# State factors begin with three chunks' cosines; text rows on ScalarE; chunks 4 and 6 summed by GpSimd, out of order; up scale at the ninth row tile

## The edit

The text rows are normalised by ScalarE (scale and bias; GpSimd makes the bias) in place of VectorE. VectorE's factors begin with the cosines of chunks 0 to 2, as soon as the cosine table is there, and their sines follow; the copy of the identity goes behind the factors. Only chunks 4 and 6 are summed by GpSimd, and TensorE takes the chunks in the order 0, 1, 2, 3, 5, 4, 7, 6. The gate total is asked for two chunks later on VectorE. On ScalarE the sum over the third up piece and a load of the exponential's table go behind the copies of the rows; the fourth piece's sum is cut into four parts that stand where parts of the down sum stood, and four of those move into the loop of exponentials, at units 6, 8, 11 and 13. The up total and scale move from behind the row normalisation to row tiles 7 and 8 of the maxima loop.

```diff
@@ -44,6 +44,7 @@
 GT = GRP * SEQ // 128
 GU = 5
 UNITS = 2 * GU
+UP_TOTAL = 8
 ALL = PAIRS * UNITS
 LAG = 10
 
@@ -67,8 +68,8 @@
 DOWN_ORDER = (1, 2, 0, 3)
 ABS_PARTS = 4
 
-ABS_EARLY = 5
-ABS_AT = (2, 3, 4)
+ABS_EARLY = 1
+ABS_AT = (2, 3, 4, 6, 8, 11, 13)
 ABS_BY_ACT = ABS_EARLY + len(ABS_AT)
 ABS_BY_DVE = (14, 16, 18, 20, 22, 24, 26, 28)
 UP_AHEAD = 3
@@ -80,8 +81,11 @@
 B_AT = [NB // 2 - 1 - k for k in range(NB // 2)] + [NB // 2 + k for k in range(NB // 2)]
 Q_AT = [NQ // 2 - 1 - k for k in range(NQ // 2)] + [NQ // 2 + k for k in range(NQ // 2)]
 TURNS = [NB * NQ * p + NB * NQ // 2 for p in range(NP)] + [NB * k + NB // 2 for k in range(NQ // 2)]
-SUMMED = (3, 4, 5, 6)
-KERNEL_BANKS = (4, 4, 4, 4, 5, 5, 5, 6)
+SUMMED = (4, 6)
+CHUNK_ORDER = (0, 1, 2, 3, 5, 4, 7, 6)
+FIRST_COSINES = 3
+UP_SUMS = 7
+KERNEL_BANKS = (4, 4, 4, 4, 5, 5, 6, 3)
 RING = 4
 WORK = 16330
 KEY_BLOCKS = ((0, 1, 2), (3, 4), (5,))
@@ -155,6 +159,7 @@
         rs = sb("rstd", [128, 3])
         mh = sb("minus_half", [128, 1])
         mone = sb("minus_one", [128, 1])
+        text_bias = sb("text_bias", [128, 1])
         acc = sb("abs_sums", [128, 3, ABS_PARTS * PIECES])
         tot = sb("abs_totals", [128, 3])
         ws = sb("weight_scales", [128, 3])
@@ -265,7 +270,7 @@
         s_x, s_s, s_k, s_kc, s_kd, s_tr, s_h0 = sem("input_products"), sem("state_factors_cos"), sem("kernel_in_psum"), sem("kernel_copied_act"), sem("kernel_copied_dve"), sem("rows_transposed"), sem("rows_copied")
         s_ib = sem("identity_rounded")
         s_abs, s_tot, s_pt, s_ws, s_w1, s_w2, s_up = sem("abs_sums"), sem("abs_totals_of_partitions"), sem("abs_totals"), sem("weight_scales"), [sem(f"{n}_rounded") for n in ("gate", "up", "down")], sem("weights_quantised"), sem("up_rounded_pool")
-        s_mv, s_ve, s_rs = sem("variances"), sem("variances_offset"), sem("rstds")
+        s_mv, s_ve, s_rs, s_tb = sem("variances"), sem("variances_offset"), sem("rstds"), sem("text_bias_made")
         s_xbt, s_xb, s_xp, s_xT = sem("text_normalised"), sem("rows_normalised"), sem("normalised_transposed"), sem("transposed_copied")
         s_pj, s_q1, s_r1, s_q2, s_q3 = sem("projected"), sem("parts1"), sem("rests1"), sem("parts2"), sem("parts3")
         s_vp, s_v, s_on, s_pad = sem("values_projected"), sem("values_copied"), sem("ones_set"), sem("shift_ones_set")
@@ -441,7 +446,7 @@
                 for c in range(FC):
                     ins = tr(bank[7][:, 128 * c:128 * c + 128], xbt[:, 128 * c:128 * c + 128], ident)
                 ins.then_inc(s_xp, 1)
-                for k in range(CHUNKS):
+                for k in CHUNK_ORDER:
                     pe.wait_ge(s_t, k + 1)
                     if k in SUMMED:
                         pe.wait_ge(s_ss, SUMMED.index(k) + 1)
@@ -455,11 +460,11 @@
                                 ins = mm(kernel_bank(k)[NA * j:NA * j + NA, i, :], SF[k % RING][u][:, i, NA * j:NA * j + NA], T[:, HJ * (CH * k + i) + j, :],
                                          start=(u == 0), stop=(u == terms - 1))
                     ins.then_inc(s_k, 1)
-                    if k == CHUNKS - 4:
+                    if k == 4:
 
                         pe.wait_ge(s_xT, 1)
                         total(0, 1, bank[TOTALS])
-                pe.wait_ge(s_kc, 2)
+                pe.wait_ge(s_kc, 3)
                 pe.wait_ge(s_kd, 1)
                 for b in range(NB):
                     ins = tr(HT[:, b // 4, b % 4, :], KC[:, b, :], ident[0:HJ * NA, 0:HJ * NA])
@@ -491,8 +496,6 @@
                     ins = tr(bank[7][:, 64 * c:64 * c + 64], xb[0:64, 1, 128 * c:128 * c + 128], ident[0:64, 0:64])
                 ins.then_inc(s_xp, 1)
                 project(3, TEXT)
-                pe.wait_ge(s_ws, 1)
-                total(1, 2, bank[6])
                 pe.wait_ge(s_xT, 3)
                 project(0, STATE).then_inc(s_pj, 1)
                 project(1, STATE).then_inc(s_pj, 1)
@@ -509,7 +512,6 @@
                     n, matrices = (0, spread_k) if kind == "k" else (1, spread_q)
                     if i == 0:
                         pe.wait_ge(s_sel, 16)
-                        pe.wait_ge(s_ws, 2)
                     pe.wait_ge(s_q3, n + 1)
                     if i >= 2:
                         wait_spread(pe, i - 2)
@@ -642,6 +644,8 @@
                         scores(n, 0)
                     if r < ALL:
                         rows(r)
+                    if r == UP_TOTAL:
+                        total(1, 2, bank[OX][:, SEQ:])
                     if 0 <= n < ALL:
                         scores(n, 1)
                     for i in SPREAD_AT.get(r, ()):
@@ -657,6 +661,7 @@
                     if VALUES_AT <= r < VALUES_AT + 3:
                         if r == VALUES_AT:
 
+                            pe.wait_ge(s_ws, 2)
                             pe.wait_ge(s_nm, 2)
                             wait_spread(pe, len(SPREAD) - 1)
                         ins = project_values(r - VALUES_AT)
@@ -832,19 +837,30 @@
                 A(by_step(tw)[:, 0:NB // 2, :], ft, ACT.Sin, scale=-PART, bias=cst[:, SBI:SBI + 1])
                 A(by_step(tw)[:, NB // 2 + 1:, :], ft[:, 0:NB // 2 - 1, :], ACT.Sin, scale=cst[:, SSC:SSC + 1], bias=cst[:, SBI:SBI + 1]).then_inc(s_ts, 1)
 
+                act.wait_ge(s_txt, 16)
+                act.wait_ge(s_tb, 1)
+                A(xbt, TX[:], ACT.Identity, scale=rs[:, 0:1], bias=text_bias[:]).then_inc(s_xbt, 1)
+
                 def abs_sum(m, r, junk):
 
                     slot = 4 * m + r
                     act.wait_ge(s_raw[slot], 16)
                     if m == 1 and r:
-                        act.wait_ge(s_abs, (1, PIECES + 1, PIECES + 3)[r - 1])
+                        act.wait_ge(s_abs, (1, PIECES + 1)[r - 1])
                     A(junk, raw_slot[slot], ACT.Abs, accum_out=acc[:, m, r:r + 1]).then_inc(s_abs, 1)
+
+                def up_abs_part(i):
+
+                    cut = slice(HID // 4 * i, HID // 4 * i + HID // 4)
+                    act.wait_ge(s_raw[7], 16)
+                    act.wait_ge(s_abs, PIECES + 3)
+                    A(q_piece[2][3][:, cut], raw_slot[7][:, cut], ACT.Abs, accum_out=acc[:, 1, 3 + i:4 + i]).then_inc(s_abs, 1)
 
                 def down_abs_sum(k):
 
                     cut, piece = down_part(k)
                     act.wait_ge(s_raw[piece], 32)
-                    act.wait_ge(s_abs, 2 * PIECES + max(k - ABS_PARTS + 1, 0))
+                    act.wait_ge(s_abs, PIECES + UP_SUMS + max(k - ABS_PARTS + 1, 0))
                     A(q_piece[2][3][:, cut], raw_slot[piece][:, cut], ACT.Abs, accum_out=acc[:, 2, k:k + 1]).then_inc(s_abs, 1)
 
                 def down_abs_sums(k):
@@ -861,17 +877,19 @@
                     abs_sum(0, r, q_piece[0][r])
 
                 act.wait_ge(s_xp, 1)
+                act.wait_ge(s_a2, 1)
                 v = bank[7].rearrange("p (c t) -> p c t", c=FC)
                 nc.scalar.copy(xT[:, :, NH:SEQ], v)
                 nc.scalar.copy(xT[:, :, SEQ:], v[:, :, 64:128]).then_inc(s_xT, 1)
                 act.wait_ge(s_bd, 2)
                 abs_sum(1, 0, q_piece[2][3])
                 abs_sum(1, 1, q_piece[0][0])
-                abs_sum(1, 2, q_piece[2][3])
                 act.wait_ge(s_k, 4)
                 copy_kernel(nc.scalar.copy, 0, 4).then_inc(s_kc, 1)
-                act.wait_ge(s_k, CHUNKS - 1)
-                copy_kernel(nc.scalar.copy, 4, 3).then_inc(s_kc, 1)
+                act.wait_ge(s_k, 6)
+                copy_kernel(nc.scalar.copy, 4, 2).then_inc(s_kc, 1)
+                act.wait_ge(s_k, 7)
+                copy_kernel(nc.scalar.copy, 7, 1).then_inc(s_kc, 1)
                 round_weights(0, 0)
 
                 def rows_out(b0, n):
@@ -883,10 +901,10 @@
                     nc.scalar.copy(dst(slice(64, 128), 0), src(1)).then_inc(s_h0, 1)
                     nc.scalar.copy(dst(slice(0, 64), 1), src(2)).then_inc(s_h0, 1)
 
-                A(sc[0][:, SPARE:SPARE + 1], mh[:], ACT.Exp)
                 rows_out(0, 2)
                 rows_out(2, 1)
-                abs_sum(1, 3, q_piece[2][3])
+                abs_sum(1, 2, q_piece[2][3])
+                A(sc[0][:, SPARE:SPARE + 1], mh[:], ACT.Exp)
 
                 act.wait_ge(s_xp, 2)
                 nc.scalar.copy(xT[:, :, 0:128], bank[XBANK].rearrange("p (c t) -> p c t", c=FC)).then_inc(s_xT, 1)
@@ -920,18 +938,18 @@
                 part2(2)
                 for i in (3, 4, 5):
                     copy_spread(i)
-                down_abs_sum(0)
+                up_abs_part(0)
                 part1(3)
                 copy_spread(6)
                 part2(3)
                 for i in (7, 8):
                     copy_spread(i)
-                down_abs_sum(1)
+                up_abs_part(1)
                 copy_spread(9)
-                down_abs_sum(2)
-                down_abs_sum(3)
+                up_abs_part(2)
+                up_abs_part(3)
                 part1(4)
-                down_abs_sum(4)
+                down_abs_sum(0)
```

(30 more changed lines are left out.)

## The program it belongs to

```python
# h: 192 rows of 512, K[h, l] = 2 Re( sum_n C[h,n] * exp(dtA[h,n] * l) )
K = 2.0 * jnp.einsum('chn,hnl->chl', C * (jnp.exp(dtA) - 1.0) / A, jnp.exp(dtA[:, :, None] * ell)).real
h = jnp.concatenate([K, txt], axis=1)                    # 320 rows x 512
h = h + attention(layernorm(h), Wq, Wk, Wv, Wo, bo)      # 32 heads of 16, 8 key heads

def _quant_weight(w):
    scale = jnp.mean(jnp.abs(w)) + 1e-5                  # one scale for the whole matrix
    return jnp.clip(jnp.round(w / scale), -1.0, 1.0), scale
# feed forward on layernorm(h), 512 -> 2048 -> 512, rows quantised to 8 bits:
h = h + qlinear(silu(qlinear(x, w_gate)) * qlinear(x, w_up), w_down)
```

## Where the time went without the edit

| | before |
|---|---|
| time, median of 3 runs | 181.1 us (180.73 to 181.26) |
| the profiled execution's own time | 181.07 us |
| its span, slowest core | 178.9 us (176.9 to 178.9 over the cores) |
| VectorE busy | 125.0 us |
| ScalarE busy | 120.9 us |
| GpSimd busy | 81.2 us |
| TensorE busy | 134.5 us |
| chain that ended last, by engine | PE 51%, DVE 26%, ACT 6%, issue 6%, POOL 5%, DMA 3% |

### Profiler output for the unedited kernel

The page is one execution under the profiler, slowest core; times in us unless marked ns, Lnnn a source line. Parts: engine busy times, 40 slices in busy tenths (PEclk is TensorE's granted clock), DMA queues, the critical chain, the costliest instruction groups (busy, mean ns, idle before and its releaser), DMA issues.

```text
span 178.8 us, 3614 instructions; the slowest of 8 cores (176.9 to 178.9 us)
## 1 busy us (share of the span) xinstructions
PE 134.5 (75%) x1400; PEld 77.3 (43%) x1400; DVE 125.0 (70%) x257; ACT 120.9 (68%) x236; POOL 81.2 (45%) x80
## 2 busy tenths in 40 slices
PE   0002100686898979789999998999998999899992
PEld 0002100576787957458334433434334434345542
DVE  1799999999374367995799979742004847889661
ACT  2899999999486266666775765775664146776540
POOL 2002059999963400897408967996000432322000
PEclk9999999999999999969999999999999999999999
DMA  5999999500099999442125100000000000000012
GB/s 135 243 310 313 350 324 352 198 7 4 4 293 281 319 317 268 88 110 68 44 62 239 29 7 3 0 1 5 0 0 0 0 4 0 0 0 0 4 59 88
DMA packets 7488, 20.24 MB, mean 113 GB/s; under 512 B 1136, under 2 KB 4464, under 8 KB 5680
## 3 DMA queue, kind: packets, MB, share of 16 engines
q1 hardware_dynamic: 7392, 19.95, 36.6%
q10 hardware_dynamic: 80, 0.07, 0.1%
HBM read 17.22 MB, written 0.66 MB: 100 GB/s over the span
## 4 chain that ended last, share of the span: by engine, by line
PE 51%; DVE 26%; ACT 6%; issue 6%; POOL 5%; DMA 3%; SPq 0%; DVEq 0%; POOLq 0%; ACTq 0%
PE banks L629 6%; PE banks L573 6%; PE banks L595 5%; PE banks L539 5%; DVE work L301 4%; POOL work L1110 4%; PE banks L598 3%; PE banks L725 3%; PE banks L746 3%; DMA quantised_weights<-params 2%; PE banks L472 2%; PE banks L577 2%; PE banks L729 2%; PE banks L503 2%; DVE maxima L1375 2%
## 5 line engine op out<-in xcount | busy, mean ns | idle before, releaser
L1375 DVE TENSOR_REDUCE maxima<-banks 128x2 f32<-128x640 f32 x40 | 32.3, 816 | 7.9 <-PE banks L539 7.6
L1132 POOL TENSOR_SCALAR quantised_weights<-quantised_weights 128x2048 bf16<-128x2048 int16 x12 | 22.6, 1912 | 0.0
L970 ACT ACTIVATE raw_weights<-banks 128x320 f32<-128x320 f32 x40 | 16.0, 438 | 9.3 <-PE banks L573 5.6
L970 ACT ACTIVATE work<-banks 128x320 f32<-128x320 f32 x40 | 16.8, 440 | 7.4 <-PE banks L573 5.1
L841 ACT ACTIVATE quantised_weights<-raw_weights 128x2048 bf16<-128x2048 f32 x8 | 15.2, 1906 | 0.8 <-DMA raw_weights<-w_up 0.8
L455 PE MATMUL banks<-work 128*32 128x16 f32 x576 | 11.7, 214 | 4.7 <-POOL work L1104 1.6
L1122 POOL TENSOR_SCALAR quantised_weights<-raw_weights,inverse_weight_scales 128x2048 int16<-128x2048 f32 x4 | 7.9, 1976 | 16.1 <-PE banks L517 10.8
L725 PE MATMUL banks<-quantised_weights,raw_weights 128*128 128x512 bf16 x64 | 14.6, 379 | 0.6 <-DVE work L1487 0.5
L434 PE MATMUL banks<-constants 128*128 128x128 f32 x8 | 2.0, 438 | 16.7 <-DVE moments L1247 16.7
L301 DVE TENSOR_TENSOR work<-work,banks 128x768 f32<-128x768 f32 x16 | 14.0, 937 | 0.0
L573 PE MATMUL banks<-work 98*128 98x320 bf16 x48 | 13.4, 303 | 0.5 <-ACT raw_weights L970 0.3
(11 more groups left out here) (247 smaller groups left out, 331.1 us busy)
## 6 DMA issues: line engine op xcount, KB each, us to landing
raw_weights<-w_gate SPq DMA_DIRECT2D x4, 1024.0 KB, 13.6
raw_weights<-w_up SPq DMA_DIRECT2D x4, 1024.0 KB, 23.8
raw_weights<-w_down SPq DMA_DIRECT2D x4, 1024.0 KB, 15.4
work<-work SPq DMA_DIRECT2D x18, 80.0 KB, 6.6
attention_weights<-wq SPq DMA_DIRECT2D x1, 1024.0 KB, 19.2
attention_weights<-wo SPq DMA_DIRECT2D x1, 1024.0 KB, 7.7
quantised_weights<-spreads SPq DMA_DIRECT2D x1, 720.0 KB, 9.2
out<-raw_weights SPq DMA_DIRECT2D x2, 256.0 KB, 2.0
```

Source lines behind the costliest of these rows:

```text
L970: A(dst, bank[h][:, 0:SEQ], ACT.Exp).then_inc(s_e, 1)
L1132: g.tensor_scalar(q_piece[m][r], q_piece[m][r].bitcast(I16), 1.0, -1.0, ALU.min, ALU.max).then_inc(s_w2, 1)
L1375: v.reduce_max(mx[:, 2 * r:2 * r + 2], ps[:, k:k + 2, 0:SEQ], axis=AX.X).then_inc(s_mr, 1)
```

## Timing with the edit

The kernel now needs 2.0% more time.

The changed kernel took 185.11 us (184.76 to 185.47) against 181.18 us of the kernel before in the same series: a ratio of 1.0205, 95% interval 1.0164 to 1.0245. The forecast was 179.0 us with a range up to 180.8 us; the kernel became slower by 3.9 us. In a few executions, one of the kernel before and three of the last experiment among them, some cores show a clock lowered for much longer and the time is some 8% longer; the times and ratios given leave these out.

The account below looks back on a forecast made before the run. Between 29 and 49 us it took VectorE's 16 state factors to bound the kernel, behind them GpSimd's sums and TensorE's last chunks. 181.1 - 2.8 - 0.2 + 0.6 + 0.3 = 179.0 us, range 177.4 to 180.8 us.

Parts of the forecast that it names:

- VectorE's factors bound the stage: State factors, 29 to 49 us: starting the first cosine earlier ends the last factor about 2.6 us earlier, at some 43.3 us.
- TensorE has only the last two chunks left when VectorE is done: End of the chunk stage: only chunks 7 and 6 remain, 2.5 to 2.8 us; kernel complete at about 46.2, 2.8 us less.
- The load of the exponential's table: ScalarE, 1.28 us of the chain: the load leaves the path, but transposes end about then, so some 0.2 us less.
- The up scale and the sums in the loop: Up total and scale in VectorE's maxima add about 0.6 us; four more ScalarE sums in the exponentials' loop add 0.3 us.
- The forecast's rival: Eleventh exponentials unit: ScalarE waits 2 to 3 us for GpSimd's fourth up piece, sums cost 2.5 us; 181.8 us; slower: 0.10.

Follow-up runs that it names:

- the last experiment: The changed kernel with 20 dummy products in place of 4 while TensorE waits for the text rows, 32 more recorded passes: 184.84 us, ratio to before 1.0170.

## Afterwards

### Why the prediction was wrong

The forecast was 179.0 us, 2.2 us faster; the kernel became 3.9 us slower, 185.11 against 181.18 us. The main cause, shown: with only two chunks summed by GpSimd, TensorE has 96 more recorded passes, 672 in place of 576, and each costs more than its own time, because TensorE's instructions come no faster than about 128 pairs of weight load and pass in 3.6 us. On the slowest core the stage from the state vectors to the complete kernel grew from 19.8 to 21.4 us. With the sums and the order of chunks put back the kernel took 182.47 us, 2.6 us less; with the second pass of chunks 3 and 5 left out it took 181.49 us, 3.6 us less.

**VectorE's factors bound the stage, so that their lead of 2.6 us shortens it by as much: this step failed.** VectorE's lead came as forecast (factors from 29.20 us, not 31.76). But before the change GpSimd limited the stage at least as closely, as the timeline of the kernel before shows:

```profile
30.60 7.89 POOL L1104 TENSOR_TENSOR work<-work 128x384 f32<-128x384 f32 x8
...
38.74 6.99 DVE L301 TENSOR_TENSOR work<-work,banks 128x768 f32<-128x768 f32 x8
38.89 7.16 POOL L1110 TENSOR_TENSOR work<-work 128x768 f32<-128x768 f32 x4 [0.40 <-DVE work L301]
```

GpSimd makes the second state table and then the time factors until 38.5 us, waits 0.40 us for VectorE, and only then makes the four sums, back to back, until 46.1 us, with TensorE waiting for them. VectorE's last factor was ready at 45.73 us, 0.3 us ahead of the last sum, so an earlier factor could gain little more than the 0.40 us. The forecast named those sums and still took VectorE's last factor for what ends the stage. With the sums and the up scale both put back, so that the lead of VectorE was left, the stage was only 0.6 us shorter and the time was 181.14 us against 181.21 us, no difference. In the kernel with just the sums put back GpSimd is on the chain of waits from 26.73 to 45.03 us without VectorE.

**TensorE has only the last two chunks left when VectorE is done, 2.5 to 2.8 us: this step failed too, and it is the one that turned the sign.** The forecast took the price of 144 passes and did not add up the stream in front of them. In the changed kernel VectorE's last factor was ready at 44.28 us, 1.0 us later than forecast, as it had waited 1.01 us for TensorE; TensorE then stood in a pause, still had 211 passes, the gate total and one more pause to go, and took 6.2 us, to 50.52 us, where the forecast wanted an end at 46.2 us. Chunks 3 and 5, in two passes each, add together 96 recorded passes, 1.9 us at the 19.4 ns of one (2.48 us for 128), and the stream no longer waits for another engine at which a pause could hide: four pauses of 0.76 to 1.15 us, in which TensorE waits for no engine, lie bare. 206 + 128 + 127 + 127 + 86 records (two of them the gate total's) took 17.6 us, from 32.89 to 50.52 us.

The pauses hang on the count of instructions. With 32 more passes put in front, all before the stage, the first pause moved from the 206th pass to the 175th, and the time stayed (1.0170 times that of before, against 1.0205). Nor does a faster pass help: on three of the eight cores the second block of the changed kernel took 1.54 us in place of 2.48, and the third began 3.58 us after the second's start all the same. The trace counts five fetches of instructions by DMA, 16 KB each, between 32 and 51 us; it does not name the engine that they are for. The Trainium skill, Runtime: NRT & Kernel Launch, section Instruction fetch mechanics, says that an engine's instructions are refilled in blocks of 16 KiB, 256 instructions, while the one before is executed, and that the cost of a boundary is mostly hidden. The block agrees with this trace: 127 or 128 pairs of weight load and pass between two pauses. That the cost is hidden does not hold here: 0.76 to 1.15 us at each. Why a block comes no sooner stays open.

**The load of the exponential's table: right.** The forecast took 0.2 us for it. From the kernel's end to the first part of the keys the changed kernel needed 10.8 us in place of 11.05 us, and the load is off the chain.

**The up scale and the sums in the loop: right in kind, too small in size.** The forecast took 0.6 + 0.3 us. The step costs 1.3 us: 182.47 us with it and 181.14 us without it, the sums of GpSimd being put back in both. Three parts of it can be read. The two instructions and the total took 0.55 us, from the first exponential to the copy of the values, on cores whose clock did not fall there (6.8 us before, 7.35 us after). ScalarE's sums in the loop took 0.5 us up to the first kept outputs (14.05 and 14.54 us on every core), as its units there are filled. And the stretch at the lower clock grew to 6.8 us, on some cores, in each of the four traced kernels with the late scale and in none of the three with the early one. On the slowest core the way from the first exponential to the copy of the values grew by 2.0 us, from 8.05 to 10.02 us; with the 0.55 us taken off, some 1.4 us are left for the clock, an estimate. What in the late scale lengthens that stretch is not isolated: TensorE is busy 2.17 of 4 us before it, and was busy 2.05 of 4 before the shorter one.

The forecast's rival was that GpSimd would finish its fourth up piece too late and ScalarE would wait. It did not come: the up scale was made 18.4 us later, not 13, and the piece was still done 2.9 us before its space was needed. The rival's 181.8 us is no sum of its terms either: a wait of 2 to 3 us and 2.5 us for the sums, in place of 0.3, give 183.2 to 184.2 us.

The two losses do not add exactly: 2.6 and 1.3 us make the 3.9 us, but with only the up scale put back the gain was 0.9 us, 184.22 us; in that kernel a table load then stood behind a sum that waited for its weights, and the keys came 0.2 to 1.0 us later behind the complete kernel, which accounts for a part of the difference and was not taken apart further. The slowest core also lost 0.4 us late in the loop, between the second and third pair's outputs, beside waits of 0.4 and 0.2 us for a row of shifts. It does not come with the order of work: with 32 more passes in front the same way took 14.3 us on every core, as before the change. Its cause was not tested.

### What to carry to other kernels

Before crediting an engine's head start, follow what its consumers wait for when it comes earlier: an engine that works back to back beside it (GpSimd here, for 18 us) takes its place at once, and the chain of waits shows only one of two that end nearly together. Work taken from an engine in a pipeline is priced by the whole stream of the engine that gets it, its idle gaps put in line, and not by the last pieces of it. Where TensorE runs very many short products, count instructions: leaving 96 passes out shortened the stage on the slowest core by 2.55 us, about 27 ns each and not the 19 ns of one, and the pace of the instruction blocks, 3.6 us for 128, is 28 ns.

### What the runs showed of the hardware

In a stream of short float32 products (weights of 32 columns, 16 columns moving) TensorE executes 128 recorded passes in 2.48 us and then, in the rows shown, stands idle for 0.7 to 1.4 us before the next 127 or 128, so that a block comes each 3.6 us or so (starts at 37.66, 41.28 and 44.90 us; 3.3 to 3.9 us over the eight cores). On three cores of that trace one block ran in 1.54 us, 12 ns a pass, and the pause behind it was the longer for it, core 3:

```profile
36.85 1.54 PE L460 MATMUL banks<-work 128*32 128x16 f32 x128 [0.88 <-issue]
40.43 2.48 PE L460 MATMUL banks<-work 128*32 128x16 f32 x127 [2.04 <-issue]
```

The kernel before had such pauses too, 0.96 and 0.61 us after its 206th and 334th pass on its slowest core; the later ones fell together with waits for GpSimd. The trace's DMA view of 32 to 51 us, kernel after:

```profile
q8 instruction: 5, 0.08, 1.8%
```

TensorE's clock changed nothing there. In the kernel before, the granted clock was 0.50 on four of the eight cores for 13.7 us from about 40 us on, and the stage took 19.8 us on all eight. With 32 more passes in front, the stage ran at a granted clock of 0.50 on the core whose stretch is shown next, and it took 17.5 us (32.89 to 50.37), against 17.6 us at full clock with the change alone.

```profile
30.00:52.00 22.00, 15.99 (x686) 15.11 (x687) 14.97 (x22) 16.25 (x20) 16.72 (x14) 0.50 0.18 60
```

The same copy of the identity, 128 x 128 to bf16, took VectorE 1.02 us beside GpSimd's products of time factors, 0.21 us while GpSimd was idle, and 1.60 us in the kernel with the sums and the up scale put back, where it fell beside GpSimd's last sum and first rounding.
